# Attention outputs and normalized tokens transposed by DMA instead of by TensorE

## The chip, the cores and the metric

The kernel runs on the eight NeuronCores of one Trainium2 chip. Each core takes one sequence of the batch of eight, 4096 tokens of 1024 features, and no core talks to another. A core has TensorE (PE; its weight loads are a row of their own, PEld), VectorE (DVE), ScalarE (ACT), GpSimd (POOL), a queue engine (SP) and 16 DMA engines which every queue shares. The metric is the device time of the slowest core in microseconds (us).

## The reference

One transformer layer, with a layer norm ahead of and behind each half ("sandwich"):

```python
x = x + _layernorm(attn(_layernorm(x)))     # attn: 16 heads of 64, causal, Wq Wk Wv Wo with biases
x = x + _layernorm(ffn(_layernorm(x)))      # ffn: relu(x @ q(W1).T + b1) @ q(W2).T + b2

def _quantize(W):
    gamma = jnp.mean(jnp.abs(W))
    return jnp.clip(jnp.round(W / (gamma + EPS)), -1.0, 1.0)
```

The layer norms have no weights (eps 1e-5). The feed-forward is 1024 to 4096 to 1024, its weights ternary. Input and output are float32.

## The kernel before, in words

The 4096 tokens are 32 tiles of 128 tokens (index t) and 8 windows of 512 tokens (index g or w). A first stage (`steps_q`) normalizes the first tiles and projects three windows' keys, queries and values. The main stage (`steps_a`) then does causal attention, eight head pairs for each window, in chunks of 128 keys: 1152 chunks, taken two at a time, so 576 blocks. A block is two score products ("qk", line 803), two exponentials on ACT (line 1182) and the two value products ("pv", line 823) of the block before. Keys and values come from DRAM into five buffers of four chunks each ("kvload", line 589 of the queue engine's program).

All other work of TensorE in the main stage is a list of jobs, `stream`, from which a planner (`plan`, function `fill`) puts a share into each block: a budget of 6 units while projections remain (`RATE_P`), then 7 (`RATE`), where one matmul of 512 columns costs one unit and one transpose 0.3. So the number of attention blocks is fixed, and what the budget doesn't reach is left for a tail behind the last block. The jobs, in order: projections ("v", "k", "q") of the last windows, with the output projection of tiles 0 to 3 woven in; then for each window w the first feed-forward product ("ff1", 32 jobs of 8 matmuls, line 874) and a mix from `tail_of(w)`: the second product of window w ("ff2", 8 jobs of 32 matmuls, line 884) with the output projection of window w+1 ("wo", two jobs of 8 matmuls for a tile, line 865). A job goes into PSUM, in one of two banks (six in the tail), from which DVE or ACT carries it off ("evict").

Two transposes stand in this chain. The attention output of a tile is stored to DRAM in token order and read back by SP ("otr", line 656) into `s_otr`; job "tro" transposes its eight 128x128 blocks on TensorE (line 861) into a bank, and DVE copies it to `s_oT` (line 1055), one of two buffers, the stationary operand of wo. Behind wo, DVE and ACT take the tile through two layer norms (steps "ln2s", "ln2x", "ln2n"; each norm's reciprocal root is two small ACT instructions, step "rs", lines 1132 and 1134). The last step writes the normalized tile to `s_ln3` (line 1103); job "tr3" transposes it on TensorE (line 870), and DVE copies it (line 1059) into `s_ln3T`, the moving operand of ff1. There are 32 tro and 32 tr3 jobs.

What sets the order: `stream` is taken from its head; a job that isn't ready (`ready`) stops the filling, except that a "q" job may be pulled ahead. tro is ready when its read has been issued, tr3 when ln2n of its tile stands in the list, ff2 of the first windows when all 64 slabs of the weights are quantized ("quant", lines 1027 and 1030, 0.6 of a slab for each block once the last projection is done). `loads_for_wo` issues the read of tile t once tro of tile t-2 is planned. Every engine runs its own steps of the list in the list's order and waits on semaphores; SP's are the stores of projections, the kvloads, the query loads, the stores of attention outputs ("norm") and the reads "otr".

## Time and profile before

| | |
|---|---|
| median of the timed runs | 2284.86 us (2284.65 to 2285.18, 3 runs) |
| the profiled execution's own time | 2278.24 us |
| its span on the slowest core | 2276.7 us (cores 2267.0 to 2276.7) |
| busy, share of the span | PE 91%, PEld 46%, ACT 58%, DVE 44%, POOL 7% |
| mean granted TensorE clock of the eight cores | 0.974 to 0.977 of full speed |

How to read it: the profile shows one execution on the slowest core. Busy times leave out register, branch, semaphore and DMA-issuing instructions. A matmul's duration counts from its issue to its modelled end, and matmuls overlap, so the pace of TensorE is read from the starts of successive instructions and not from the mean duration. "<-" names what ended an idle time. The granted clock has two levels, 2.4 GHz (1.00) and 1.2 GHz; a figure between them is a mean over a stretch.

### The profile page before, as it was taken

How to read it: one execution, taken by the hardware profiler on the slowest of the kernel's cores; microseconds unless marked ns; L12 is line 12 of the kernel's file. 1: busy time of each engine (PE TensorE's matmuls, PEld its weight loads, DVE VectorE, ACT ScalarE, POOL GpSimd, SP SyncE). 2: the span in 40 equal slices, each digit the busy share in tenths (PEclk: the TensorE clock that was granted, in tenths of full speed). 3: DMA queues.
4: the chain of work that ended last, by engine and by line, in shares of the span. 5: the costliest groups of instructions: out<-in, count | busy, mean ns of one | idle time of the engine just before them, and what ended most of it. 6: DMA issues, size and time to landing. Idle time of an engine off the chain costs nothing.

```text
span 2276.7 us, 49206 instructions; the slowest of 8 cores (2267.0 to 2276.7 us)
## 1 busy us (share of the span) xinstructions
PE 2076.1 (91%) x17700; PEld 1056.8 (46%) x17700; DVE 1008.1 (44%) x1723; ACT 1329.6 (58%) x1613; POOL 150.6 (7%) x272
## 2 busy tenths in 40 slices
PE   4978897899988989899989998999889999999998
PEld 1433443445544544455445554455445544444443
DVE  3465775774235763432343234332433253442603
ACT  0235776778866786677767777777667722112130
POOL 1010020110000110000000000000000000000100
PEclk8989998999998999999999999999999999999999
DMA  8786899766354553322342223322432131221201
GB/s 165 209 279 192 241 280 257 219 196 186 104 153 134 182 181 113 122 83 60 97 145 87 58 82 126 111 65 62 127 128 62 52 104 65 75 93 37 95 17 65
DMA packets 164087, 290.73 MB, mean 128 GB/s; under 512 B 47760, under 2 KB 82576, under 8 KB 163856
## 3 DMA queue, kind: packets, MB, share of 16 engines
q1 hardware_dynamic: 121296, 144.18, 21.6%
q0 software_dynamic: 42560, 143.42, 20.8%
q8 instruction: 152, 2.49, 0.4%
q14 instruction: 79, 0.65, 0.1%
HBM read 229.34 MB, written 67.37 MB: 130 GB/s over the span
## 4 chain that ended last, share of the span: by engine, by line
PE 76%; DVE 8%; issue 7%; ACT 5%; DMA 4%; DVEq 0%; ACTq 0%; SPq 0%; POOL 0%; POOLq 0%
PE pF L874 15%; PE pF L884 11%; PE pS L803 11%; PE pO L823 9%; PE pS L884 6%; PE pF L756 6%; PE pS L874 5%; ACT s_PT L1182 4%; PE pF L750 3%; PE pF L865 3%; PE pS L756 2%; DVE s_st L899 2%; DVE s_st L900 2%; PE pS L865 1%; DMA KV<-s_stK 1%
## 5 line engine op out<-in xcount | busy, mean ns | idle before, releaser
L1182 ACT ACTIVATE s_PT<-pS,s_cneg 128x1024 bf16<-128x1024 f32 (+3 forms) x1152 | 1133.5, 1040 | 313.5 <-PE pS L803 312.5
L803 PE MATMUL pS<-s_q,s_kv 64*128 64x512 bf16 (+3 forms) x2304 | 364.3, 369 | 96.9 <-ACT s_PT L1182 92.6
L823 PEld LDWEIGHTS pO<-s_kv,s_PT 128*128 128x128 bf16 x8448 | 338.2, 98 | 141.2 <-issue 24.8
L874 PE MATMUL pF<-s_ln3T,s_w1q 128*128 128x512 bf16 x1536 | 368.4, 382 | 5.3 <-DVE s_ln3T L1059 4.8
L823 PE MATMUL pO<-s_kv,s_PT 128*128 128x65 bf16 x8448 | 358.5, 194 | 5.4 <-DVE s_PT L996 5.4
L884 PE MATMUL pF<-s_w2q,s_hT 128*128 128x512 fp8e4 x1376 | 332.8, 384 | 8.2 <-DVE s_z L1053 4.0
L1132 ACT ACTIVATE s_rstd<-s_st,s_eps 128x1 f32<-128x1 f32 x128 | 37.6, 294 | 418.3 <-DVE s_st L902 418.3
L1069 DVE TENSOR_SCALAR s_hT<-pF,s_b1T 128x512 bf16<-128x512 f32 x160 | 120.1, 750 | 274.6 <-PE pF L874 273.7
L874 PEld LDWEIGHTS pF<-s_ln3T,s_w1q 128*128 128x128 fp8e4 x1536 | 135.3, 98 | 196.7 <-issue 59.0
L884 PEld LDWEIGHTS pF<-s_w2q,s_hT 128*128 128x128 bf16 x1376 | 122.3, 98 | 175.7 <-issue 57.0
L803 PEld LDWEIGHTS pS<-s_q,s_kv 64*128 64x128 bf16 x2304 | 111.6, 93 | 186.1 <-issue 145.6
L884 PE MATMUL pS<-s_w2q,s_hT 128*128 128x512 fp8e4 x672 | 147.8, 379 | 0.0
L1078 DVE TENSOR_TENSOR s_y<-pF,s_b 128x512 f32<-128x512 f32 x43 | 29.7, 691 | 247.4 <-PE pF L884 247.4
L874 PE MATMUL pS<-s_ln3T,s_w1q 128*128 128x512 bf16 x512 | 113.5, 379 | 0.0
L756 PE MATMUL pF<-s_ln1T,s_wq 128*128 128x512 bf16 x384 | 101.1, 397 | 9.8 <-ACT s_stK L1143 4.3
L996 DVE TENSOR_TENSOR s_PT<-s_PT,s_tri 128x256 bf16<-128x256 bf16 x256 | 65.6, 285 | 100.0 <-ACT s_PT L1182 98.8
L667 POOL DMA_DIRECT2D s_gbuf<-w x128 | 71.6, 560 | 535.9 <-DVE s_gcol L921 296.2
L750 PE MATMUL pF<-s_wv,s_ln1T 128*128 128x512 bf16 x384 | 98.0, 389 | 3.4 <-DVE s_stV L940 2.4
L884 PEld LDWEIGHTS pS<-s_w2q,s_hT 128*128 128x128 bf16 x672 | 65.0, 98 | 75.9
L865 PE MATMUL pF<-s_woT,s_oT 128*128 128x512 bf16 x392 | 99.1, 387 | 0.0
L756 PE MATMUL pF<-s_ln1T,s_wk 128*128 128x512 bf16 x368 | 93.0, 391 | 2.7 <-DVE s_stV L940 2.7
L921 DVE TENSOR_REDUCE s_gcol<-s_gbuf 128x1 f32<-128x1024 f32 x64 | 76.6, 1210 | 19.1 <-DMA s_gbuf<-w 19.1
(111 smaller groups left out, 1514.1 us busy)
## 6 DMA issues: line engine op xcount, KB each, us to landing
s_kv<-KV SPq DMA_DIRECT2D x288, 260.0 KB, 2.8
s_gbuf<-w POOLq DMA_DIRECT2D x128, 512.0 KB, 5.4
s_xb<-x SPq DMA_DIRECT2D x32, 512.0 KB, 7.4
s_xr<-x POOLq DMA_DIRECT2D x32, 512.0 KB, 5.4
X<-s_z POOLq DMA_DIRECT2D x32, 512.0 KB, 3.0
s_tb<-X POOLq DMA_DIRECT2D x32, 512.0 KB, 6.0
y<-s_y POOLq DMA_DIRECT2D x32, 512.0 KB, 3.0
KV<-s_stV SPq DMA_DIRECT2D x16, 528.0 KB, 6.0
```

Source lines behind the costliest of these rows:

```text
L667: e.dma_start(s_gbuf[n % 4][:], d_w1[k] if k < 32 else d_w2[k - 32]).then_inc(m_g[n % 4], 16)
L750: m = e.matmul(bank, s_ln1T[g % 2][:, c * 512 + tl * 128:c * 512 + (tl + 1) * 128], s_wv[:, c * D + half * 512:c * D + (half + 1) * 512], ...
L756: m = e.matmul(bank, s_w[:, c * D + j * 128:c * D + (j + 1) * 128], s_ln1T[g % 2][:, c * 512:(c + 1) * 512], start=(c == 0), stop=(c == DC ...
L803: m = e.matmul(pS[n % 2][:, par * 512 + lo:(par + 1) * 512], kv[ro, (c % 4) * 128:(c % 4 + 1) * 128], s_q[q % 3][ro, lo:512], start=True, ...
L823: m = e.matmul(pO[par][:, t * 128:t * 128 + 65], s_PT[n % 4][:, par * 512 + t * 128:par * 512 + (t + 1) * 128], kv[:, vo:vo + 65], start=( ...
L865: m = e.matmul(bank, s_oT[t % 2][:, k * 128:(k + 1) * 128], s_woT[:, k * D + half * 512:k * D + (half + 1) * 512], start=(k == 0), stop=(k ...
L874: m = e.matmul(bank, s_w1q[:, fc * 1024 + k * 128:fc * 1024 + (k + 1) * 128], s_ln3T[:, k * 512:(k + 1) * 512], start=(k == 0), stop=(k == ...
L884: m = e.matmul(bank, s_hT[:, k * 512 + (t % 4) * 128:k * 512 + (t % 4 + 1) * 128], s_w2q[:, k * 1024 + half * 512:k * 1024 + (half + 1) * ...
L921: e.reduce_sum(s_gcol[:, k:k + 1], s_gbuf[k % 4][:], AX.X, apply_absolute_value=True).then_inc(v_gam, 1)
L996: e.tensor_mul(sl, sl, t2).then_inc(v_mask, 1)
L1069: e.tensor_scalar(s_hT[:, fc * 512:(fc + 1) * 512], bank, s_b1T[:, fc:fc + 1], 0.0, ALU.add, ALU.max).then_inc(v_f, 1)
L1182: e.activation(hv(s_PT[n % 4][:])[:, :, lo:512], hv(pS[n % 2][:])[:, :, lo:512], AF.Exp, bias=s_cneg[:, pr:pr + 1], scale=0.125).then_inc( ...
```

## The change

The reads "otr" become transposing DMAs from DRAM straight into `s_oT`; `s_otr`, the job tro and its copy are gone. SP gets a new step at "ln2n": it waits for the normalized tile and issues a transposing DMA from `s_ln3` into its quarter of `s_ln3T`, with four new semaphores `m_ln3`; the job tr3 and its copy are gone. Both kinds are issued by SP. TensorE waits for the DMAs where it waited for the copies: the first half of wo for `m_otr`, the first ff1 job of a window for all four `m_ln3`. The read of tile t now waits for wo of tile t-2 (it writes the buffer that wo reads). ln2n of tile t on DVE waits until the DMA out of the same `s_ln3` buffer, four tiles earlier, has landed. In the planner wo is ready when its read stands in the list; the first ff1 job of a window needs ln2n of all four tiles in the list; in `tail_of`, wo of the next window's tiles stands ahead of the first four ff2 jobs, one ff2 job earlier than before.

```diff
--- before.py
+++ after.py
@@ -147,12 +147,8 @@
         for i in range(8):
             t = 4 * (w + 1)
             if w + 1 < NG:
-                if 0 < i < 5:
-                    out += [("wo", t + i - 1, 0), ("wo", t + i - 1, 1)]
                 if i < 4:
-                    out.append(("tro", t + i))
-                else:
-                    out.append(("tr3", t + i - 4))
+                    out += [("wo", t + i, 0), ("wo", t + i, 1)]
             out.append(("ff2", 4 * w + i // 2, i % 2))
         return out
 
@@ -169,27 +165,26 @@
 
                 if 0 < j < 5:
                     stream += [("wo", j - 1, 0), ("wo", j - 1, 1)]
-                stream.append(("tro", j) if j < 4 else ("tr3", j - 4))
     last_k, last_proj = ("k", NG - 1, 7), ("q", NG - 1, 7)
     for w in range(NG):
         stream += [("ff1", w, fc) for fc in range(FC)]
         stream += tail_of(w)
     fjobs = []
-    mms = {"tr": DC, "v": DC, "k": DC, "q": DC, "gam": 1, "tro": DC, "wo": DC, "tr3": DC, "ff1": DC, "ff2": FC}
-    cost = {"tr": 0.3, "tro": 0.3, "tr3": 0.3}
+    mms = {"tr": DC, "v": DC, "k": DC, "q": DC, "gam": 1, "wo": DC, "ff1": DC, "ff2": FC}
+    cost = {"tr": 0.3}
     P["fjobs"] = fjobs
     steps = P["steps_a"]
-    state = {"mm": 0, "otr": 0, "tro": 0, "ln3": 0, "proj": True, "keys": True, "slab": 0.0, "budget": 0.0}
+    state = {"mm": 0, "otr": 0, "wo": 0, "ln3": 0, "proj": True, "keys": True, "slab": 0.0, "budget": 0.0}
 
     def window_ready(w, g, pr):
 
         return w < (g if pr > 0 else g - 1)
 
     def ready(job, g, pr):
-        if job[0] == "tro":
+        if job[0] == "wo":
             return job[1] < state["otr"]
-        if job[0] == "tr3":
-            return job[1] < state["ln3"]
+        if job[0] == "ff1" and job[2] == 0 and state["ln3"] < 4 * job[1] + 4:
+            return False
         if job[0] == "ff1" and job[1] == 0:
             return slabs["quant"] > job[2] + 1
         if job[0] == "ff2" and job[1] < 4:
@@ -257,8 +252,8 @@
                 stream.pop(0)
                 state["mm"] = 0
                 steps.append(("evict", i))
-                if job[0] == "tro":
-                    state["tro"] = job[1] + 1
+                if job[0] == "wo" and job[2] == 1:
+                    state["wo"] = job[1] + 1
         return done
 
     def behind(done):
@@ -274,7 +269,7 @@
             after_evict(fjobs[i])
 
     def loads_for_wo(g, pr):
-        while (not state["keys"] and state["otr"] < min(NT, state["tro"] + 2)
+        while (not state["keys"] and state["otr"] < min(NT, state["wo"] + 2)
                and window_ready(state["otr"] // 4, g, pr)):
             steps.append(("otr", state["otr"]))
             state["otr"] += 1
@@ -485,7 +480,6 @@
 
 
         r2 = contextlib.ExitStack()
-        s_otr = [sb(r2, f"s_otr{i}", [128, 1024], BF16) for i in range(2)]
         s_z = [sb(r2, f"s_z{i}", [128, 1024], F32) for i in range(2)]
         s_xr = [sb(r2, f"s_xr{i}", [128, 1024], F32) for i in range(2)]
         s_ln3 = [sb(r2, f"s_ln3_{i}", [128, 1024], BF16) for i in range(4)]
@@ -508,6 +502,7 @@
         m_q = [sem(f"m_q{i}") for i in range(3)]
         m_ot = [sem("m_ot0"), sem("m_ot1")]
         m_otr = [sem("m_otr0"), sem("m_otr1")]
+        m_ln3 = [sem(f"m_ln3_{i}") for i in range(4)]
         m_xr = [sem("m_xr0"), sem("m_xr1")]
         m_ts = [sem("m_ts0"), sem("m_ts1")]
         m_tb = [sem("m_tb0"), sem("m_tb1")]
@@ -652,8 +647,18 @@
                     for k in range(2):
                         e.wait_ge(m_ot[k], 16 * 4 * (t // 4 + 1))
                     if t >= 2:
-                        e.wait_ge(t_f, f_no[("tro", t - 2)] + 1)
-                    e.dma_start(s_otr[t % 2][:], rows(d_o, t)).then_inc(m_otr[t % 2], 16)
+                        e.wait_ge(t_f, f_no[("wo", t - 2, 1)] + 1)
+                    e.dma_start_transpose(s_oT[t % 2][:].rearrange("p (c x) -> p c x", c=DC), rows(d_o, t)
+                                          ).then_inc(m_otr[t % 2], 16)
+                elif s[0] == "ln2n":
+                    t = s[1]
+                    e.wait_ge(v_ln3, t + 1)
+                    if t >= 4:
+
+                        e.wait_ge(t_f, f_no[("ff1", t // 4 - 1, FC - 1)] + 1)
+                    e.dma_start_transpose(
+                        s_ln3T[:].rearrange("p (c x) -> p c x", c=DC)[:, :, (t % 4) * 128:(t % 4 + 1) * 128],
+                        s_ln3[t % 4][:]).then_inc(m_ln3[t % 4], 16)
 
 
         def prog_pool(e):
@@ -831,18 +836,15 @@
                     bank = bank_of(i)
                     if k0 == 0:
                         bank_wait(e, i)
-                        if job[0] == "tro":
+                        if job[0] == "wo" and job[2] == 0:
                             e.wait_ge(m_otr[job[1] % 2], 16 * (job[1] // 2 + 1))
-                        elif job[0] == "wo" and job[2] == 0:
-                            ev_wait(e, fev[f_no[("tro", job[1])]], a_f, v_f)
                             if job[1] == 0:
                                 e.wait_ge(m_wo, 16)
-                        elif job[0] == "tr3":
-                            e.wait_ge(v_ln3, job[1] + 1)
                         elif job[0] == "ff1":
                             w = job[1]
                             if job[2] == 0:
-                                ev_wait(e, fev[f_no[("tr3", 4 * w + 3)]], a_f, v_f)
+                                for k in range(4):
+                                    e.wait_ge(m_ln3[k], 16 * (w + 1))
                             if w == 0:
                                 e.wait_ge(v_quant, job[2] + 1)
                         elif job[0] == "ff2" and job[1:] == (0, 0):
@@ -857,18 +859,11 @@
                         e.matmul(bank[:, 0:2], s_ones_sq[:], s_gacc[:], start=True, stop=True).then_inc(t_f, 1)
                         continue
                     for k in range(k0, k1):
-                        if job[0] == "tro":
-                            m = e.transpose(bank.bitcast(BF16)[:, k * 128:(k + 1) * 128],
-                                            s_otr[job[1] % 2][:, k * 128:(k + 1) * 128], s_ident[:])
-                        elif job[0] == "wo":
+                        if job[0] == "wo":
                             _, t, half = job
                             m = e.matmul(bank, s_oT[t % 2][:, k * 128:(k + 1) * 128],
                                          s_woT[:, k * D + half * 512:k * D + (half + 1) * 512],
                                          start=(k == 0), stop=(k == DC - 1))
-                        elif job[0] == "tr3":
-                            t = job[1]
-                            m = e.transpose(bank.bitcast(BF16)[:, k * 128:(k + 1) * 128],
-                                            s_ln3[t % 4][:, k * 128:(k + 1) * 128], s_ident[:])
                         elif job[0] == "ff1":
                             _, w, fc = job
                             m = e.matmul(bank, s_w1q[:, fc * 1024 + k * 128:fc * 1024 + (k + 1) * 128],
@@ -1051,13 +1046,6 @@
                             e.wait_ge(m_ts[t % 2], 16 * (t // 2))
                         cols = slice(half * 512, (half + 1) * 512)
                         e.tensor_add(s_z[t % 2][:, cols], bank, s_bo[:, cols]).then_inc(v_f, 1)
-                    elif job[0] == "tro":
-                        e.tensor_copy(s_oT[job[1] % 2][:], bank.bitcast(BF16)).then_inc(v_f, 1)
-                    elif job[0] == "tr3":
-                        t = job[1]
-                        dst = s_ln3T[:].rearrange("p (c x) -> p c x", c=DC)[:, :, (t % 4) * 128:(t % 4 + 1) * 128]
-                        e.tensor_copy(dst, bank.bitcast(BF16).rearrange("p (c x) -> p c x", c=DC)
-                                      ).then_inc(v_f, 1)
                     elif job[0] == "ff1":
                         _, w, fc = job
                         if (w, fc) == (0, 0):
@@ -1099,7 +1087,7 @@
                     b = n3 % 8
                     e.wait_ge(a_rstd, 2 * n3 + 2)
                     if t >= 4:
-                        e.wait_ge(t_f, f_no[("tr3", t - 4)] + 1)
+                        e.wait_ge(m_ln3[t % 4], 16 * (t // 4))
                     e.tensor_scalar(s_ln3[t % 4][:], s_z[t % 2][:], s_st2[b][:, 0:1], s_rstd[b][:],
                                     ALU.subtract, ALU.mult).then_inc(v_ln3, 1)
                 elif s[0] == "ln4s":
```

## Rows read from the trace of the kernel before

**Rows 1.** The chain that ended last, shares by engine.

```profile
PE 76%; DVE 8%; issue 7%; ACT 5%; DMA 4%; DVEq 0%; ACTq 0%; SPq 0%; POOL 0%; POOLq 0%
```

**Rows 2.** Busy time by stretch: us, then each engine, clock, DMA share, GB/s.

```profile
640.00:720.00 80.00, 63.89 (x619) 34.81 (x618) 43.09 (x77) 50.01 (x64) 4.68 (x9) 0.89 0.47 144
...
1400.00:1600.00 200.00, 187.65 (x1911) 100.83 (x1909) 65.08 (x115) 147.83 (x156) 5.30 (x10) 1.00 0.27 83
...
2000.00:2100.00 100.00, 100.00 (x494) 46.46 (x493) 28.11 (x49) 24.30 (x43) 5.02 (x10) 1.00 0.13 44
```

**Rows 3.** PE by time in the tail: start us, length us, instruction, count.

```profile
2111.03 1.89 PE L865 MATMUL pS<-s_woT,s_oT 128*128 128x512 bf16 x8
2112.76 1.89 PE L865 MATMUL pF<-s_woT,s_oT 128*128 128x512 bf16 x8
2114.48 0.61 PE L861 MATMUL pF<-s_ident,s_otr 128*128 128x128 bf16 x8
2114.93 7.07 PE L884 MATMUL pS<-s_w2q,s_hT 128*128 128x512 fp8e4 x32
2121.83 3.62 PE L865 MATMUL pS<-s_woT,s_oT 128*128 128x512 bf16 x16
2125.29 0.61 PE L870 MATMUL pS<-s_ident,s_ln 128*128 128x128 bf16 x8
2125.74 7.07 PE L884 MATMUL pF<-s_w2q,s_hT 128*128 128x512 fp8e4 x32
```

**Rows 4.** PE by time, blocks with and without jobs; idle in brackets.

```profile
813.58 0.60 PE L803 MATMUL pS<-s_q,s_kv 64*128 64x512 bf16 x4
814.12 1.69 PE L874 MATMUL pF<-s_ln3T,s_w1q 128*128 128x512 bf16 x7
...
816.23 0.61 PE L803 MATMUL pS<-s_q,s_kv 64*128 64x512 bf16 x4
...
842.29 0.39 PE L803 MATMUL pS<-s_q,s_kv 64*128 64x512 bf16 x2
...
844.30 0.39 PE L803 MATMUL pS<-s_q,s_kv 64*128 64x512 bf16 x2
...
852.38 4.01 PE L884 MATMUL pF<-s_w2q,s_hT 128*128 128x512 fp8e4 x10 [1.34 <-DVE s_w2q L1030]
```

**Rows 5.** DVE by time in the tail: copy of tro and last ln2n.

```profile
2120.09 0.67 DVE L1055 COPY s_oT<-pF 128x1024 bf16<-128x1024 bf16 x1
...
2124.95 0.81 DVE L1103 TENSOR_SCALAR s_ln<-s_z,s_st,s_rstd 128x1024 bf16<-128x1024 f32 x1 [0.86 <-ACT s_rstd L1134]
```

**Rows 6.** What PE waited for: us in total, times, longest us.

```profile
PE pS L803 <- ACT s_PT L1182: 92.6, 147, 2.1
...
PE pF L874 <- DVE s_ln3T L1059: 4.8, 1, 4.8
...
PE pF L861 <- DMA s_otr<-O: 3.5, 1, 3.5
```

**Rows 7.** DMA issues: queue, count, KB each, median us to landing.

```profile
s_kv<-KV SPq DMA_DIRECT2D x288, 260.0 KB, 2.8
...
s_otr<-O SPq DMA_DIRECT2D x32, 256.0 KB, 3.2
...
O<-s_ot SPq DMA_DIRECT2D x64, 128.0 KB, 3.0
```

**Rows 8.** Tile s_otr: the reads: landing of the DMAs.

```profile
DMA to landing us min/median/max: 2.5/3.2/5.8
```

**Rows 9.** What SP waited for: us in total, times, longest us.

```profile
SPq L588 <- PE pO L823: 1073.9, 245, 9.4
```

**Rows 10.** SP by time at the first two reads of attention output.

```profile
637.78 0.84 SPq L656 DMA_DIRECT2D s_otr<-O  x2
```

**Rows 11.** PE at the first tro job, and DVE at the last ln2n of window 0.

```profile
643.54 0.61 PE L861 MATMUL pF<-s_ident,s_otr 128*128 128x128 bf16 x8 [3.48 <-DMA s_otr<-O]
...
707.58 0.81 DVE L1103 TENSOR_SCALAR s_ln<-s_z,s_st,s_rstd 128x1024 bf16<-128x1024 f32 x1
```

## The prediction

> **What bounds the kernel now.** I read the chain of waits first, then the busy times by stretch, then TensorE's instructions by time in the tail and in the attention stage, then waits and DMA issues. The chain is TensorE for 76% of the span [rows 1]. By stretch there are two regimes: in the tail, from about 1850 us, TensorE is busy all the time at the full clock, and in the middle of the attention stage it is busy 94% and ACT 74% [rows 2]. The reader is to see that in the tail each instruction group starts where the one before has been issued, with no gap [rows 3], and that a block with seven jobs' matmuls lasts 816.23 - 813.58 = 2.65 us, while a block without jobs lasts 844.30 - 842.29 = 2.01 us, then paced by the two exponentials on ACT [rows 4]. So nearly everywhere TensorE's issue time sets the end, and a job taken from TensorE is time saved, unless what replaces it is late.
>
> The profiled execution took 2278.24 us, 6.6 us under the median of 2284.86. I sum against the profiled one and add 6.6 at the end.
>
> **Part 1, the transposes leave TensorE.** A tro job holds TensorE from 2114.48 to 2114.93, 0.45 us; a tr3 job from 2125.29 to 2125.74, also 0.45 us (the 0.61 shown is to the modelled end) [rows 3]. There are 32 + 32: 64 x 0.45 = 28.8 us. By the list of jobs 23 of them (tro 21 to 31, tr3 20 to 31) lie in the tail: 10.4 us directly. The other 41 lie in attention blocks, whose number is fixed. Each held 8 x 0.3 = 2.4 units of budget, which the planner now gives to matmuls, at (2121.83 - 2114.93) / 32 = 0.216 us each [rows 3], 1.51 us for a block's seven. So 41 x 2.4 = 98 matmuls, 21.2 us, leave the tail, while the blocks grow by 98 x 0.216 - 41 x 0.45 = 2.7 us: net 18.5 us, and with the tail's own 10.4 the same 28.8.
>
> **Part 2, fewer empty blocks.** From about 822 to 852 us no job is ready, since ff2 waits for the quantized weights; TensorE's wait there ends with DVE's quantization [rows 4]. Quantization of its last 32 slabs runs 51 blocks from the last projection. These hold 51 x 7 = 357 units; before they got 32 ff1 jobs, one tr3 and one tro, 261 units, so 13.7 blocks were empty. After, ff1 and both halves of wo of tile 4, which now stands ahead of ff2, 272 units, so 12.1. Filling an empty block takes 2.65 - 2.01 = 0.64 us where the same matmuls elsewhere take 1.51: 1.6 x 0.87 = 1.4 us gained.
>
> **Part 3, DVE.** 64 copies of 0.67 us [rows 5] go, 43 us of an engine busy about a third of these stretches [rows 2]. It is off the path except where ACT, which takes its steps in order, stands before a reciprocal root until DVE's statistics come and the exponentials come late: of PE's 92.6 us of waits for exponentials [rows 6] a few us may go. Bounds 0 and 6 us of gain; I take 0, the tail's rows showing no wait of PE for DVE at all.
>
> **Part 4, the transposing DMAs.** No row shows one. The plain read of the same 256 KB lands in 2.5 to 5.8 us, median 3.2 [rows 7, 8]; that is the lower bound. The nearest row for short pieces is the store O<-s_ot, 128 KB in 512 pieces of 256 bytes, 3.0 us [rows 7]; twice that is 6.0. The upper bound takes the eight 128-column blocks of a tile as eight such transfers one behind the other, 8 x 3.0 = 24 us. I take L = 5 us, between the two nearest rows. What covers it:
>
> - wo of tile t+2 needs a read issued when wo of tile t has left TensorE. Between stand two ff2 jobs (2114.93 to 2121.83, 6.9 us each) and one tile's wo (2111.03 to 2114.48, 3.45): 17.3 us in the tail [rows 3], some 30 us in attention (80 matmuls at seven for 2.65 us). SP takes its steps in order, and a DMA of ln3 can stand ahead of the read, so 2L must fit. At L = 5, 10 of 17.3: hidden.
> - The first ff1 of a window needs ln3 of the window's fourth tile. Its wo ends about 2114.65 in the example and ln2n 2125.76 (2124.95 + 0.81), 11.1 us later [rows 3, 5]; five ff2 jobs, 34.5 us, now stand between. Cover for the DMA 23 us: hidden, in seven windows.
> - For window 0 this cover is three q jobs only, as at the very first read. There the old kernel waits too: 3.5 us for the first read, which took from 637.78 to about 643.5 [rows 10, 11], and 4.8 us at the first ff1 [rows 6], with the granted clock at a mean of 0.89 of full speed around [rows 2]. The first wo now stands one q job behind where tro stood, which about pays for a slower read; the first ff1 follows ln2n (done 708.39 [rows 11]) by more than the old one's copy allowed. Between -6 us and +8 us, both places and their clock together; I take 0.
>
> The SP queue gets 32 more issues and a wait for DVE before each. Behind them stand kvloads, query loads, and stores of projections and attention outputs; TensorE waits for the first two. SP idles before kvloads, 1073.9 us in 245 waits [rows 9]. A kvload is issued when the oldest of five buffers is free, so the next four, 16 chunks less two already begun, are loaded: some 7 blocks of 2.65, 18 us, less 2.8 for landing [rows 7], 15 us of cover. A wait for one normalization and L ahead fit. The issue itself takes SP about 0.42 us for a plain read [rows 10]; even 2 us would not show. ln2n's new wait on DVE is for a DMA four tiles (over 40 us) old; PE's waits on `m_otr` and `m_ln3`, behind which every score product queues, are the ones priced above.
>
> **The sum.** 28.8 + 1.4 = 30.2 us; 2278.2 - 30.2 = 2248.0; with 6.6 for the median 2254.6, say 2255. Its own range, with 0 to 6 of part 3 and -6 to +8 of window 0: 2243 to 2263.
>
> **A rule against it.** Rows 3 show eight blocks transposed in 0.45 us of TensorE. The Trainium skill, "VectorE: DVE Perf Modes", The three transpose paths, gives 1309 ns for a 128x128 block by DMA against 390 ns on TensorE; no run here shows the DMA. If the blocks of a tile ran one behind the other at that price, an estimate of L would be 10.5 us, and this would be the second rival below; if they overlap as the pieces of a plain read do, the forecast stands.
>
> **Rivals.**
>
> *Slower: the transposes land too late.* The place is wo of the third and fourth tile of a window in the tail, six tiles. Each stalls by 2L - 17.3, so the saving of 30.2 is gone at 2L = 22.3, L above 11.2 us: from there it is slower. At L = 15: 6 x 12.7 = 76 us, and three windows' ff1 another 2L - 23 = 7 each, 21; together +67, so 2322; towards the upper bound of 24 the kvload's 15 us cover is gone as well, and it passes 2400. For it: TensorE leaves no slack, and two streams share one queue with the keys. Against: the plain read needs a third of that.
>
> *Half hidden: L between 8.7 and 11.* The same six tiles stall a few us: at L = 10, 6 x 2.7 = 16 us lost, 2271. For it: nothing in the rows excludes it. Against: the same 3.2 us.
>
> *The gain doesn't reach the end because jobs stop being ready.* A wo that isn't ready, or the first ff1 waiting for ln2n in the list, leaves blocks empty, and an empty block costs 0.87 us later. To lose 25 us takes some 29 more, 2280. Against: by the list ff1 stands 160 matmuls (23 blocks) behind the wo it needs, and ln2n is listed two blocks after that wo; two reads are always listed ahead.
>
> **Chances.** Forecast 0.73; half hidden 0.08; not ready 0.04; slower 0.15. Of the last two, 0.02 each lie within 0.2% (4.6 us, about what a measurement can tell from no change). The range 2244 to 2280 holds the forecast but for its edges and most of the two middle cases, about 0.82. Faster 0.83, same 0.04, slower 0.13.
>
> **What would show it.** Right: no rows of lines 861, 870, 1055, 1059; in the tail wo and ff2 back to back; the attention stage reaching about ff2 of tile 17 (before: the output projection of tile 20, ahead of ff2's second half of tile 16); landing of the two transposing DMAs under 8 us; no wait of PE on `s_oT` or `s_ln3T` beyond window 0. Wrong: waits of PE for those DMAs in the tail, or kvloads landing late and score products waiting for `s_kv`. A landing above 11 us would overturn the forecast.

## The result, and the profile after

The changed kernel took 2255.24 us (2251.8 to 2259.75) where the kernel before took 2284.65 to 2285.44 beside it: a ratio of 0.9871, 95% interval 0.9849 to 0.9893. On another chip the changed kernel took 2243.93 to 2250.88 us, ratio 0.9864 [0.9836, 0.9891]. Executions in which the cores of a die fell to a lower granted clock, three of this kernel's six and some of the kernel before too, are left out of every comparison here.

The page of the changed kernel, busy time by engine (us, share of the span, instructions) and then the chain's shares by engine:

```profile
PE 2061.4 (91%) x17188; PEld 1034.4 (46%) x17188; DVE 969.3 (43%) x1659; ACT 1330.0 (59%) x1613; POOL 149.7 (7%) x272
...
PE 74%; DVE 8%; issue 7%; DMA 5%; ACT 5%; DVEq 0%; ACTq 0%; SPq 0%; POOL 0%; POOLq 0%
```

The chain is still TensorE's, 74% where it was 76 [rows 1]: the same bound, with less work on it. The three stretches of [rows 2], on core 4, in the same columns (us, then each engine, clock, DMA share, GB/s):

```profile
640.00:720.00 80.00, 63.65 (x596) 31.84 (x594) 35.95 (x66) 53.11 (x68) 5.48 (x10) 0.94 0.69 164
1400.00:1600.00 200.00, 192.96 (x1917) 102.08 (x1916) 68.61 (x124) 149.45 (x161) 5.84 (x11) 1.00 0.35 93
2000.00:2100.00 100.00, 100.00 (x465) 45.34 (x464) 28.96 (x51) 25.74 (x48) 4.78 (x9) 1.00 0.23 66
```

In the tail TensorE is still busy for 100 of 100 us, but with 465 instructions where it had 494: fewer of the short ones, which were the transposes. TensorE by time there (start us, length us, instruction, count):

```profile
2077.51 3.62 PE L864 MATMUL pF<-s_woT,s_oT 128*128 128x512 bf16 x16
2080.96 7.07 PE L879 MATMUL pS<-s_w2q,s_hT 128*128 128x512 fp8e4 x32
2087.87 3.62 PE L864 MATMUL pS<-s_woT,s_oT 128*128 128x512 bf16 x16
2091.32 7.07 PE L879 MATMUL pS<-s_w2q,s_hT 128*128 128x512 fp8e4 x32
2098.23 3.62 PE L864 MATMUL pF<-s_woT,s_oT 128*128 128x512 bf16 x16
```

The two groups of 0.45 us of [rows 3] are gone, and each group starts where the one before has been issued: 2077.51 + 3.45 = 2080.96. No gap has taken their place. The landings of the two new DMAs, first the attention outputs (from DRAM), then the normalized tokens (from SBUF); the numbers after the count are SP's time for one issue in ns, min/median/max:

```profile
L651 SPq DMA_TRANSPOSE s_oT<-O x32: 1232/1240/3623, 646.9 to 2081.2; - x32
...
DMA to landing us min/median/max: 3.0/4.2/7.5
```

```profile
L659 SPq DMA_TRANSPOSE s_ln3T<-s_ln x32: 1232/1238/2044, 671.6 to 2114.0; - x32
...
DMA to landing us min/median/max: 3.0/5.1/7.1
```

Against the plain read's 2.5/3.2/5.8 [rows 8] they land 1.0 and 1.9 us later. What TensorE waited for in the changed kernel (us, times, longest us), to be set beside [rows 6]:

```profile
PE pS L808 <- ACT s_PT L1170: 97.7, 155, 2.5
...
PE pF L864 <- DMA s_oT<-O: 2.6, 1, 2.6
...
PE pF L869 <- DMA s_ln3T<-s_ln: 2.1, 1, 2.1
```

One wait for each new DMA, both at the start of window 0, and none in the tail. There is no row for `s_kv`.

Where the time went is seen best in lengths, since cores differ in when they reach the first read of attention outputs (627 to 638 us before, 626 to 649 after; the work up to there is the same). These are medians over the eight cores, in us; a "PV product" is a value product of an attention block, and the tail begins with the last of them:

| kernel | first read to first ff1 | to first ff2 | to last PV product | tail, to the end | first read to end |
|---|---|---|---|---|---|
| before | 84.3 | 130.2 | 983.7 | 440.1 | 1639.0 |
| changed | 69.1 | 136.9 | 992.0 | 407.1 | 1605.0 |
| changed, second chip | 67.7 | 137.2 | 992.4 | 407.1 | 1605.8 |

The whole part that was changed became 34.0 us shorter: the tail 33.0, and the attention stage, which took in more of the tail's work, 0.8 (1198.8 to 1198.0).

### The profile page after: what moved, and what is told of

Its sections match the earlier page's. It is cut to its first block, busy times and chain, and to the rows that moved or that the text cites. A ratio compares the mean times of both kernels' runs of the same rounds, so it can differ in the third digit from the quotient of the medians.

```text
span 2258.2 us, 48042 instructions; the slowest of 8 cores (2231.6 to 2258.2 us)
## 1 busy us (share of the span) xinstructions
PE 2061.4 (91%) x17188; PEld 1034.4 (46%) x17188; DVE 969.3 (43%) x1659; ACT 1330.0 (59%) x1613; POOL 149.7 (7%) x272
## 4 chain that ended last, share of the span: by engine, by line
PE 74%; DVE 8%; issue 7%; DMA 5%; ACT 5%; DVEq 0%; ACTq 0%; SPq 0%; POOL 0%; POOLq 0%
PE pF L869 15%; PE pS L808 11%; PE pF L879 10%; PE pO L828 9%; PE pS L879 7%; PE pS L869 5%; PE pF L761 5%; PE pF L864 4%; ACT s_PT L1170 4%; PE pF L755 3%; PE pS L761 2%; DVE s_st L894 2%; DMA KV<-s_stK 2%; DVE s_st L895 2%; DMA Q<-s_stK 2%
## 5 line engine op out<-in xcount | busy, mean ns | idle before, releaser
L808 PE MATMUL pS<-s_q,s_kv 64*128 64x512 bf16 (+3 forms) x2304 | 365.9, 371 | 101.2 <-ACT s_PT L1170 97.7
L879 PE MATMUL pF<-s_w2q,s_hT 128*128 128x512 fp8e4 x1280 | 313.4, 386 | 0.4 <-issue 0.3
L879 PEld LDWEIGHTS pF<-s_w2q,s_hT 128*128 128x128 bf16 x1280 | 113.7, 99 | 162.5 <-issue 51.3
L879 PE MATMUL pS<-s_w2q,s_hT 128*128 128x512 fp8e4 x768 | 167.6, 379 | 0.0
L864 PE MATMUL pF<-s_woT,s_oT 128*128 128x512 bf16 x448 | 116.1, 394 | 2.6 <-DMA s_oT<-O 2.6
L879 PEld LDWEIGHTS pS<-s_w2q,s_hT 128*128 128x128 bf16 x768 | 75.2, 98 | 90.6
```

The costliest lines, as they stand in the source:

```text
L808: m = e.matmul(pS[n % 2][:, par * 512 + lo:(par + 1) * 512], kv[ro, (c % 4) * 128:(c % 4 + 1) * 128], s_q[q % 3][ro, lo:512], start=True, ...
L864: m = e.matmul(bank, s_oT[t % 2][:, k * 128:(k + 1) * 128], s_woT[:, k * D + half * 512:k * D + (half + 1) * 512], start=(k == 0), stop=(k ...
L879: m = e.matmul(bank, s_hT[:, k * 512 + (t % 4) * 128:k * 512 + (t % 4 + 1) * 128], s_w2q[:, k * 1024 + half * 512:k * 1024 + (half + 1) * ...
```

## The experiments

The lengths in this section are medians over the eight cores, as in the table. Each ratio is to the kernel before, run on the same chip. Of each edit the main piece is shown, and the rest is left out.

**One half alone: attention outputs only.** tr3 stays a TensorE job with its copy; only the attention outputs are read transposed.

```diff
  if i < 4:
      out += [("wo", t + i, 0), ("wo", t + i, 1)]
+ else:
+     out.append(("tr3", t + i - 4))
```

> Only the attention outputs are transposed by DMA; the normalized tokens go through TensorE and a copy as before. Theory (TensorE's issue time is the bound, 0.45 us a job): the planner gets 61 more matmuls into attention and 11 tro jobs leave the tail, so from the last value product to the end 440.1 - 61 x 0.216 - 11 x 0.45 = 422.0 us; from the first read of attention output to the last value product 1198.8 + 13.2 - 21 x 0.45 - 0.9 = 1201.7; in all about -15 us against before. Rival (a part of the gain comes from DVE's copies and the first waits of window 0, not from TensorE's time): the tail is the same 422, but the attention part comes out 3 us or more under 1201.7.

Measured: ratio 0.9912 [0.9887, 0.9938]. Tail 422.0, first read to last PV product 1201.4, to the end 1623.4: 15.6 shorter than before. The attention part is the theory's 1201.7. But TensorE's waits at the first read and the first ff1 of window 0 fell from 8.0 us to 2.6 here too, which the theory had left out; so about as much was lost again elsewhere in the stage, and the agreement does not refute the rival.

**The other half alone: normalized tokens only.** tro and the plain read stay.

```diff
  if i < 4:
      out.append(("tro", t + i))
- else:
-     out.append(("tr3", t + i - 4))
```

> Only the normalized tokens are transposed by DMA; the attention outputs go through TensorE and a copy as before. Theory (issue time): 43 more matmuls in attention, 12 tr3 jobs leave the tail, one tro moves out of it: last value product to end 440.1 - 9.3 - 5.4 - 0.4 = 425.0 us; first read to last value product 1198.8 + 9.3 + 0.4 - 20 x 0.45 + 0.9 (one more empty block) = 1200.4; in all about -14 us. Rival (copies and first waits count): attention part 3 us or more under 1200.4. The two halves should add up to the whole change in either case; a sum above it by more than 4 us would say that they share a cover.

Measured: ratio 0.9943 [0.9919, 0.9968]. Tail 425.1, first read to last PV product 1202.3, to the end 1628.8: 10.2 shorter. On cores 0 and 1 the tail took 436.4 and 435.1, for which this row of core 0 has the reason (columns as in [rows 2]):

```profile
2200.00:2253.00 53.00, 53.00 (x203) 21.97 (x202) 15.55 (x27) 1.49 (x6) 3.19 (x6) 0.81 0.12 41
```

TensorE is busy throughout, but at a granted clock of 0.81: by an estimate some 10 of 53 us lost to the clock (0.19 x 53), and none to a wait.

Both tails came out as planned, 18.1 and 15.0 shorter, which add up to the whole's 33.0. The halves' gains do not: 15.6 + 10.2 = 25.8, against 34.0. Of these 8.2 us the clock on those two cores accounts for 1.4: with their tails at 425.0 the second half's median gain is 11.6. The rest lies between the first ff2 and the last PV product, which grew by 8.3 us in the first half, by 12.7 in the second and by only 8.3 in the whole. A part of it can be read from TensorE's waits. Core 0 of the kernel before, in order of time:

```profile
870.77 0.61 PE L865 MATMUL pF<-s_woT,s_oT 128*128 128x512 bf16 x2
871.21 0.61 PE L861 MATMUL pF<-s_ident,s_otr 128*128 128x128 bf16 x8
872.32 0.81 PE L884 MATMUL pF<-s_w2q,s_hT 128*128 128x512 fp8e4 x3 [0.50 <-DVE s_z L1053]
```

Jobs take two banks in turn (`bank_of`), so a job waits until VectorE or ScalarE has emptied the bank of the job two places ahead (`bank_wait`). Here only a transposing job of 0.45 us lies between wo and ff2, and ff2 stands for 0.50 us. Such waits in this stage on core 0, first before, then with the attention outputs alone, then with the normalized tokens alone (us, times, longest):

```profile
PE pF L884 <- DVE s_z L1053: 4.0, 8, 0.5
PE pF L884 <- DVE s_hT L1069: 2.3, 3, 0.8
```

```profile
PE pF L879 <- DVE s_y L1071: 5.9, 11, 0.6
```

```profile
PE pF L888 <- DVE s_z L1057: 3.5, 7, 0.5
```

With one more wait of 0.6 us before, and one of 0.8 in the second half, they come to 6.9, 5.9 and 4.3 us, nearly alike on all eight cores, and to none with both halves. So 3.3 us of the difference are here: the waits go only when no transposing job is left between long ones. Against that, each half by itself already shortens the waits of window 0 (from 8.0 us to 2.6 and 3.7; 2.9 with both), which counts twice in the halves' sum. So more than the remaining 3.5 us stays open.

**The planner gives the freed share to nobody.** The transposes' 0.3 units each are still charged, but nothing is issued for them, so the blocks of the attention stage hold the matmuls they held before.

```diff
+ if job[0] in ("tro", "tr3"):
+     k = min(max(1, int(state["budget"] / 0.3 + 0.5)), DC - state["mm"])
+     state["mm"] += k
+     state["budget"] -= k * 0.3
+ ...
+     continue
```

> The changed kernel, but the planner keeps the old order of jobs and takes the old 2.4 units of budget for each transpose that is no longer there, so that no other matmul moves forward. Theory (attention blocks are TensorE-bound): the 41 shares in attention are pure time, first read to last value product 1198.8 - 18.5 = 1180.3 us, tail 440.1 - 23 x 0.45 = 429.7; in all -29 us, as much as with the planner's filling. Rival (the gain arrives only because the planner moves matmuls out of the tail; within attention the blocks are held by the exponentials): attention part 1190 or more, total gain under 20 us.

Measured: ratio 0.9872 [0.9803, 0.9941]. Tail 429.8, first read to last PV product 1182.2, to the end 1612.0: 27.0 shorter. So most of the gain comes without filling the share; by the lengths the planner's filling is worth 7.0 us more, which the ratios (0.9872 and 0.9871) are too wide to show. Of the 16.6 us by which the attention part shrank, where 18.5 were expected, 7.1 are waits of window 0 (8.0 to 0.9), which the theory had left out. The stage from the first ff2 to the last PV product fell from 983.7 to 977.0, only 6.7 us, though 32 transposing jobs of 0.45 us, 14.4 us, and the 6.9 us of waits for a bank no longer stood in it. A part of what was freed became waiting for ScalarE's exponentials. In that stage on core 4, before and here:

```profile
PE pS L803 <- ACT s_PT L1182: 52.1, 79, 1.7
```

```profile
PE pS L820 <- ACT s_PT L1182: 63.4, 102, 2.0
```

In the median of the cores these waits rose from 53.7 to 63.5 us. A transpose taken out of an attention block gave back less than half its time there.

**Further: half of the first normalization's transposes by DMA too** (tiles 16 to 31).

```diff
+ if job[0] == "tr":
+     stream.pop(0)
+     steps.append(("trd", job[1]))
+     continue
```

> The changed kernel with the transposes of the first normalization, tiles 16 to 31, made DMAs too (16 more jobs leave TensorE, 16 copies leave DVE; SP gets 16 more issues, which wait for the query projection two windows back). Theory: 16 x 0.45 = 7.2 us more, 49 more matmuls into attention, tail 407.1 - 10.6 = 396.5 us, ratio to before about 0.984. Rival: the DMAs fall into the stretch in which the DMA engines are busy 0.5 to 0.8 of the time and hold up the key loads on the same queue: no gain over the changed kernel, TensorE waiting for s_kv or s_ln1T.

Measured: ratio 0.9879 [0.9828, 0.993]; tail 396.4, as planned, but spans of the cores 2246.1 in the median, where the changed kernel's were 2246.2 and 2242.4. By the plan the part ahead of the tail was to grow by 3.4 us (49 matmuls come, 16 transposes go); against the changed kernel's first profile it grew by all of the 10.7 that the tail lost. The loss lies before the first read, where the DMA engines are full (0.93 of the time in this stretch already in the changed kernel, core 1). Core 1, 300 to 400 us (columns as in [rows 2]; the DMA share is the last but one), and the landings of `s_ln1T` there:

```profile
300.00:400.00 100.00, 82.86 (x797) 42.22 (x795) 59.16 (x101) 67.40 (x83) 13.94 (x25) 0.93 1.07 275
```

```profile
L664 SPq DMA_TRANSPOSE s_ln1T<-s_ln x5: 1236/3192/7404, 300.2 to 396.6; - x5
...
DMA to landing us min/median/max: 9.2/9.8/11.6
```

There a transposing DMA lands after 9.8 us and can hold SP for 7.4 us. What VectorE and, in the second fence, TensorE waited for on that core (us, times, longest):

```profile
DVE s_stK L960 <- DMA KV<-s_stK: 16.8, 1, 16.8
```

```profile
PE pO L845 <- DVE s_ot L1018: 12.3, 3, 11.3
```

VectorE can't write its next K tile until the last one's store has landed, stands for 16.8 us, and TensorE then stands for 11.3 behind an attention output that VectorE had not come to. Before the first read, TensorE's waits for `s_ot` and `s_kv` come to 2.7 to 12.7 us by core, in the median 5.7, against 0 to 0.7 in the changed kernel. That is of the size of the gain that failed to come, 7.3 us; that it is all of it is not shown.

**The changed kernel again, as a base.** No edit.

> The changed kernel once more, beside the three kernels that are built from it, as their common base. From its first profile: from the first transposing read to the end some 1605 us (median of the cores; 1639 before), of which 407 after the last PV product (440 before). Both theories: a ratio to the kernel before of 0.986 to 0.990. If the gain seen at first had come from the state of that chip, the ratio would be nearer 1 and these two lengths would differ.

Measured: ratio 0.9864 [0.9836, 0.9891], lengths as in the table. The gain is not one chip's.

**Landings doubled, and tripled.** Each transposing DMA is issued n times, each after the one before has landed.

```diff
+ for i in range(n):
+     if i:
+         e.wait_ge(m_otr[t % 2], 16 * (n * (t // 2) + i))
      e.dma_start_transpose(...)
```

> Every transposing DMA is issued twice, the second after the first has landed, so the landing is doubled: in the tail from 4.2 to some 8.4 us for the attention outputs and from 4.6 to some 9.2 for the normalized tokens, and the SP queue is held by the first of the two. Theory (the landing is hidden behind 17.3 us of TensorE work in the tail, which holds two landings): by the sum of the two landings 17.6 us, so a stall of 0.3 us at six tiles, 2 us; by the order of SP's steps none, as a read that waits for a DMA of ln3 is issued 3.5 us late and lands 5 us before it is needed. Tail 407 to 409 us. In window 0 nothing covers the first read and the first ff1, so each waits one landing more: 4 + 5 = 9 us. Together 9 to 11 us slower than the changed kernel, 20 to 25 faster than the kernel before. Rival (the DMAs are already on the path everywhere, since TensorE has no slack): 64 landings of some 4.5 us, or at least those of the tail's 18, show: the tail is 30 us or more longer, and the gain is gone.

Measured: ratio 0.9967 [0.9953, 0.9982]; tail 407.1, to the tenth the changed kernel's. From the first ff2 to the last PV product 993.2 (992.4). The first read to the first ff1 grew from 67.7 to 91.2. Core 4's waits of TensorE:

```profile
PE pF L875 <- DMA s_ln3T<-s_ln: 18.9, 1, 18.9
...
PE pF L870 <- DMA s_oT<-O: 4.9, 1, 4.9
```

The cover claimed for the tail holds: twice the landing costs nothing there. In window 0 it costs 23.5 us, where 9 were expected, and from the first read to the end 24.7, where 9 to 11 were. The expectation let a landing count once at the read and once at ff1. But there SP's queue itself becomes the chain: on core 4 the fourth tile was normalized at 701.6 us, SP issued its transpose only at 717.8, behind transposes that each waited for the one before, it landed at 724.6, and ff1 started at 724.9. (In the changed kernel on the second chip: normalized at 702.5, issued at 702.5, landed at 708.2, ff1 at 708.4.) The time of this kernel, 2268.64 to 2278.2 us, is near the 2271 that the forecast's second rival gave for a landing of 10 us, but the loss lies in window 0 and not in the tail, where that rival had it.

> Every transposing DMA three times, one behind the other: landings of some 12.6 and 13.8 us in the tail, and SP held for some 10 us by each. Theory (cover of 17.3 us between a tile's output projection and the one two tiles on, 23 us ahead of a window's first ff1): by the formula of the forecast 26.4 - 17.3 = 9.1 us at six tiles, 55 us, and three first ff1 of a window later by 26.4 - 23 = 3.4 us, 10 us: tail some 472 us. By the order of SP's steps only the read for a window's fourth tile is late (issued at 20.0 after the second DMA's turn, landed at 32.6, needed at 27.6, 5 us) and the first ff1 by some 13 us, three windows: tail some 460 us. In window 0 twice 9 us more: 18. In the attention stage reads have 30 us of cover, but keys queue behind up to 20 us of SP, against a cover of 15: a few us in each of five windows, and TensorE waits for s_kv. In all 70 to 110 us over the changed kernel: slower than the kernel before by 40 to 80 us. Rival (landings are hidden anyway, at any such length): within 20 us of the changed kernel.

Measured: 2376.42 and 2376.56 us, where the kernel before took 2276.28 to 2283.07 beside it, slower by some 95 us, where 40 to 80 were expected; from the first read to the end 1730.9, 125.1 over the changed kernel's 1605.8, where 70 to 110 were expected. Tail 440.0 (433.0 to 448.6), 33 longer. The first read to the first ff1 119.2, 51.5 longer. From the first ff2 to the last PV product 1030.5, 38 longer. TensorE's waits on core 4 up to the tail, then in the tail:

```profile
PE pS L814 <- DMA s_kv<-KV: 37.3, 8, 10.9
...
PE pF L875 <- DMA s_ln3T<-s_ln: 31.7, 1, 31.7
PE pF L870 <- DMA s_oT<-O: 19.3, 3, 9.3
```

```profile
PE pF L870 <- DMA s_oT<-O: 13.9, 2, 8.4
PE pF L875 <- DMA s_ln3T<-s_ln: 12.8, 1, 12.8
```

All three places that the forecast named for a late landing are there: output projections of the tail, the first ff1 of a window, and keys that queue behind the transposes on SP. Between the doubled and the tripled landing the cover runs out. The tail's price was overestimated (33 us, where 53 to 65 were expected), window 0's underestimated (51.5, where 18 were).

**The copies' time back on VectorE.** In the changed kernel, 640 columns of a constant added to themselves after each normalization and each output projection.

```diff
+ def dum():
+     if done[0]:
+         e.wait_ge(v_dum, done[0])
+     e.tensor_add(s_dum[:], s_bo[:, 0:640], s_bo[:, 0:640]).then_inc(v_dum, 1)
+     done[0] += 1
```

> The changed kernel, with the time of the 64 removed copies given back to VectorE: after each normalization and after each second half of an output projection it adds 640 columns of a constant to itself, about 0.69 us, 44 us in all; nothing reads the result. Theory (the relief of VectorE was worth nothing, TensorE's time alone made the gain): as the changed kernel within 2 us, some 1605 us from the first transposing read to the end, tail 407. Rival (part of the gain came from VectorE's relief, through the statistics that ACT's reciprocal roots and so its exponentials wait for): up to 6 us longer, all of it before the last PV product, with more waits of TensorE for exponentials.

Measured: ratio 0.9904 [0.9879, 0.9929], the base beside it 0.9864 [0.9836, 0.9891]. An addition took 0.48 us, so 31 us in all and not 44. First read to end 1611.7, 5.9 longer than the base; all of it lies between the first ff2 and the last PV product (999.5 against 992.4, where 36 of the 64 additions stand, 17 us), the tail is 407.1 in both. ACT's waits for VectorE's statistics from 760 to 1830 us on core 4, first of this kernel, then of its base, then of the kernel before (us, times, longest):

```profile
ACT s_rstd L1133 <- DVE s_st L907: 94.6, 55, 3.3
```

```profile
ACT s_rstd L1120 <- DVE s_st L897: 89.9, 55, 3.2
```

```profile
ACT s_rstd L1132 <- DVE s_st L902: 83.0, 48, 2.8
```

The rival is borne out: time on VectorE is not free in the attention stage. TensorE's waits for the exponentials between the first ff2 and the last PV product rose from 57.4 to 61.2 us in the median of the cores, and ahead of ACT's reciprocal roots the waits grew by 4.7 us on this core. The third row shows something that the forecast had left out: the changed kernel has 7 more such waits in this stretch than the kernel before. The work that moved there from the tail brought its reciprocal roots along: from the first read to the last PV product there are 63 where there were 56.

**Each engine's time back, on the kernel with the empty share.** VectorE: the same additions with 900 columns, 0.62 us each. TensorE: eight transposes of a constant ahead of each half of an output projection.

```diff
+ if job[0] == "wo" and k0 == 0:
+     for k in range(DC):
+         e.transpose(bank.bitcast(BF16)[:, k * 128:(k + 1) * 128], s_ident[:], s_ident[:])
```

> The kernel that leaves the transposes' share of the blocks empty (its blocks hold the same matmuls as those of the kernel before), with the copies' time back on VectorE: 900 columns added after each normalization and after each output projection, some 0.68 us, 64 times; nothing reads the result. Base: from the first ff2 to the last PV product 976.9 us (median of the cores; 984 in the kernel before), tail 429.8. Theory (VectorE's time is partly on the path, as the run with smaller additions showed: 7 us for 40 additions of 0.48 us in this stage): 977 + 7 to 10 = 984 to 987, tail unchanged. Rival (that run was slower for another reason, through where the additions stood in the filled blocks): 977 to 979.

Measured: ratio 0.9926 [0.9908, 0.9944]; from the first ff2 to the last PV product 984.8, as the theory had it, 7.8 longer than its base's 977.0; tail 429.8, unchanged. (The base ran on another chip; the changed kernel's own stage differs by 0.4 us between two chips.)

> The same base with the transposes' time back on TensorE: eight transposes of a constant, 0.45 us, ahead of each half of an output projection, into the bank that its products then overwrite; no copy, nothing waits for them. Theory of the forecast (TensorE's issue time alone sets the end, also in the attention stage): 32 x 0.45 = 14.4 us more from the first ff2 to the last PV product, 991; tail 430 + 23 x 0.45 = 440. Rival (in attention blocks part of TensorE's time lies beside ACT's exponentials): 7 us or less more there, 984 or below, and the tail at 440 all the same.

Measured: ratio 0.9987 [0.9972, 1.0001]; the same stage 989.0, 12.0 longer; tail 439.6, 9.8 longer. In the tail TensorE's time counts in full (22 of the added groups stand there, 9.9 us). In the attention stage 34 stand and not 32, so 12.0 of 15.3 us count. Core 4's waits for the exponentials in that stage, with the additions, then with the transposes, beside the base's 63.4:

```profile
PE pS L822 <- ACT s_PT L1195: 69.1, 101, 2.2
```

```profile
PE pS L820 <- ACT s_PT L1185: 60.0, 101, 2.3
```

In the medians they go from 63.5 to 69.1 and to 59.9. So 5.6 of the additions' 7.8 us are seen as exponentials that come later, and the 3.3 us that the transposes do not cost came out of waits that were there anyway. So each engine has a price there: by themselves the additions cost 7.8, the transposes 12.0. Their sum, 19.8, is not the 6.7 us that the same stage gained when both were taken away. The added work stands in one piece in blocks that are full, while the old transposes were spread, with a share of the block set aside for them; whether that is the reason was not tried, and how the 6.7 us divide between the two engines stays open.

## Why the prediction held, and where its steps did not

The time, 2255, came out at 2255.24. The sum of 30.2 us stands beside 29.6 us by the times and 34.0 by the lengths of the changed part. What lies between is the part up to the first read, which the change does not touch and which spreads: 633.8 us in the median of the cores before, 640.3 in the first profile after, 636.8 in the second, 646.9 on the page's core. That the agreement is so close is luck; the terms behind it are off by more.

- *The tail* was to become 34.0 us shorter (10.4 + 21.2 us of part 1, and the matmuls of the 1.6 blocks that part 2 fills, 1.6 x 1.51 = 2.4): 33.0. That the transposes' issue time is all on the path there is also shown from the other side, 9.8 us for putting it back. The stage ends where the list said it would, after three of the eight ff2 halves of its last window.
- *The attention stage* was to grow by 2.7 us of part 1 and 1.6 x 0.64 = 1.0 us for filled blocks, 3.7; it shrank by 0.8. These terms were mis-sized or missing:
  - *Window 0* was set at 0, between -6 and +8. TensorE's waits at its first read and first ff1 were 8.0 us together before (median of the cores) and 2.9 after: -5.1, near the better bound. The first ff1 no longer waits behind a transpose and a copy (4.8 us [rows 6], 2.1 on the page of the changed kernel). Without it the stage grew by 4.3, close to the 3.7, but partly because what the next point names went both ways.
  - *Waits behind the transposes* had no term: part 1 took a transposing job for its 0.45 us alone, but the ff2 behind it also waited for VectorE to empty a bank, 6.9 us in all between the first ff2 and the last PV product, and none after the change. Against that, the waits for exponentials in the same stage rose from 53.7 to 58.3 us.
  - *VectorE's relief* (part 3) was set at 0, between 0 and 6, on the ground that the tail shows no wait of TensorE for it. That was the wrong stretch: 31 us put back cost 5.9 us, all in the attention stage; at that rate the copies' 43 us would be some 8, an estimate, and above the upper bound. In the waits for exponentials the relief is nevertheless not seen as a gain: over the whole span they rose from 92.6 to 97.7 us, and ACT's for statistics by 7 us. The step counted 98 matmuls that move and not the statistics and reciprocal roots that move with them.
- *Part 1 in attention blocks* took every transpose's 0.45 us as time saved. Without refilling, less than half of it came back (6.7 of 14.4 us), although 6.9 us of waits for a bank went as well. With refilling the whole came out right; the halves of the change show a difference of 8 us, of which the clock and the waits for a bank explain 4.7.
- *L*, the landing of a transposing DMA, was taken as 5 us: medians 4.2 and 5.1. The cover of 17.3 us for two landings held at twice the length, about the limit of 8.7 us for a landing at which the forecast's second rival began, and failed at three times.
- *SP's issue* was put at 0.42 us from the plain read; it takes 1.24. The sentence that even 2 us would not show held: SP still idles 985.6 us in 241 waits for kvload buffers, where it idled 1073.9 in 245 [rows 9], keys land after 3.0 us where they took 2.8 [rows 7], and TensorE never waits for them. SP waits 124.9 us for the normalizations, 13.8 at the longest:

```profile
SPq L583 <- PE pO L828: 985.6, 241, 8.5
...
SPq L655 <- DVE s_ln L1091: 124.9, 24, 13.8
```

The price of a block one behind the other is not what this kernel met. The Trainium skill, "VectorE: DVE Perf Modes", The three transpose paths, has 1309 ns for one 128x128 block by DMA, which made an estimate of 10.5 us for eight. The trace differs: eight blocks land in 4.2 or 5.1 us, 0.53 to 0.64 us each, and at best in 3.0. The measurement decides, and with it falls the second rival; the first, slower above 11.2 us, is what the tripled landing became. Its sum for a landing of 15 us holds a slip: the 67 us are already net of the saving, so they belong on the time before and give 2352, not 2322. The tripled landing, nearer 13, took 2376, mostly through what that sum left out, window 0 (51.5 us) and the keys.

## What to carry to other kernels

Where TensorE's rows in a stretch left no gap, work taken from it was gained nearly one for one (33.0 us of the 34.0 forecast for the tail), and the DMA in its place cost nothing while its landing fitted twice into the cover. In the stretch shared with ACT's exponentials less came back: 6.7 of 14.4 us taken out, and 12.0 of 15.3 put in were paid. So look there for what will wait for the exponentials instead, and give VectorE's time a price as well. Look also at what a short TensorE job does to the job behind it: with two banks in turn, here it left VectorE too little time to empty one. When a planner moves work between stretches, move all of it in the sum: statistics and reciprocal roots too. The place to look for a loss is where tiles follow each other without cover (here the first window), and a transposing DMA belongs where the DMA engines are not full: the same edit in the full stretch gained nothing.

## What the runs showed of the hardware that was not expected

A transposing DMA of 128x1024 bf16 holds SP for 1.24 us, against 0.32 for the read of four chunks of keys and values, and for up to 7.4 us where the DMA engines are full. It lands later from SBUF (median 5.1 us) than from DRAM (4.2), and so on all eight cores (5.0 to 5.7 against 3.5 to 4.5); whether the source or the moment of the issue makes the difference was not tried. It moves the data in short packets. The DMA packets of the kernel before, then of the changed one:

```profile
DMA packets 164087, 290.73 MB, mean 128 GB/s; under 512 B 47760, under 2 KB 82576, under 8 KB 163856
```

```profile
DMA packets 227058, 299.06 MB, mean 132 GB/s; under 512 B 114832, under 2 KB 149648, under 8 KB 226832
```

There are 67072 more packets under 512 bytes, 1048 for each of the 64 transposing DMAs.

On core 0 of the second experiment the granted clock was 1.00 in the 300 us up to 2200, with hardly a gap on TensorE, and then 0.81 in each of five successive stretches of 10 us, again without a gap: a level that held, and neither 1.00 nor 0.50. Core 1 had 0.81 in the same 53 us. The other six cores of that execution came through the same work at 1.00; what set the two apart is open.
